# First layer: convolution tiles, step tables and their last SiLU one slot sooner in the engines' orders

## The diff under test

Stage A's convolution tiles and the two `dt` units move one slot forward in the lists of PE, ACT and DVE. `dt x0` goes from chunk 1's `F4` to its `F3`, each later tile into the slot that the tile before it held, and `x8` from chunk 3's `F2` to its `F1`, alone there. PE does one tile more in chunk 1 and one less in chunk 3. `xe` goes from `F4` to `F3` on ACT and from `F3` to `F2` on DVE, where it now stands ahead of `a3`, `Ores` and `sa`. SyncE's list is a copy of PE's. The work is the same, and so is its order within each engine's stage A; the numbers of the PSUM banks follow the new order of units.

```diff
         PE_ORDER = "e0 xa xb e1 gb a0 F1 a1 dx F2 yo d0 a2 Oss Oout d1 a3 F3 d2 st F4 d3 F5".split()
         PE_FILL = {(0, "F1"): "z0 z1", (0, "F2"): "z2 n0 n1", (0, "F3"): "z3 n2 n3 z4", (0, "F4"): "z5 z6", (0, "F5"): "z7",
-                   (1, "F2"): "b0 b1 b2 b3", (1, "F4"): "dt x0", (1, "F5"): "dT x1",
-                   (2, "F1"): "x2", (2, "F2"): "x3", (2, "F3"): "cs x4", (2, "F4"): "x5", (2, "F5"): "x6",
-                   (3, "F1"): "x7", (3, "F2"): "t3 x8"}
+                   (1, "F2"): "b0 b1 b2 b3", (1, "F3"): "dt x0", (1, "F4"): "dT x1", (1, "F5"): "x2",
+                   (2, "F1"): "x3", (2, "F2"): "x4", (2, "F3"): "cs x5", (2, "F4"): "x6", (2, "F5"): "x7",
+                   (3, "F1"): "x8", (3, "F2"): "t3"}
         ACT_ORDER = "e0 e1 a0 F0 Osq bd F1 a1 F2 a2 F6 a3 F3 F4 F5".split()
         ACT_FILL = {(0, "F1"): "z0 z1", (0, "F2"): "z2", (0, "F6"): "n0 n1", (0, "F3"): "z3 z4", (0, "F4"): "n2 n3 z5 z6", (0, "F5"): "z7",
-                    (1, "F2"): "b0 b1 b2 b3", (1, "F4"): "dt x0", (1, "F5"): "x1",
-                    (2, "F0"): "h0", (2, "F1"): "x2 h1 p1", (2, "F2"): "x3 h2", (2, "F3"): "cs x4 h3", (2, "F4"): "x5 h4", (2, "F5"): "we x6",
-                    (3, "F0"): "h5", (3, "F1"): "x7 h6", (3, "F2"): "x8 h7", (3, "F4"): "xe"}
+                    (1, "F2"): "b0 b1 b2 b3", (1, "F3"): "dt x0", (1, "F4"): "x1", (1, "F5"): "h0 x2",
+                    (2, "F0"): "h1", (2, "F1"): "x3 h2 p1", (2, "F2"): "x4 h3", (2, "F3"): "cs x5 h4", (2, "F4"): "x6 h5", (2, "F5"): "we x7",
+                    (3, "F0"): "h6", (3, "F1"): "x8 h7", (3, "F3"): "xe"}
         DVE_ORDER = "Oyg xa xb gb ce a0 F0 a1 F1 a2 F2 Orv a3 Ores F3 sa F4".split()
         DVE_FILL = {(0, "F0"): "gn", (0, "F1"): "z0 z1", (0, "F2"): "z2 n0 n1", (0, "F3"): "z3 n2 n3 z4", (0, "F4"): "z5 z6 z7",
-                    (1, "F1"): "b0 b1 b2 b3", (1, "F4"): "x0 dT",
-                    (2, "F0"): "x1", (2, "F1"): "p1 x2", (2, "F2"): "x3", (2, "F3"): "cs x4", (2, "F4"): "x5",
-                    (3, "F0"): "x6", (3, "F1"): "x7", (3, "F2"): "t3 x8", (3, "F3"): "xe", (3, "F4"): "wd"}
+                    (1, "F1"): "b0 b1 b2 b3", (1, "F3"): "x0", (1, "F4"): "dT x1",
+                    (2, "F0"): "x2", (2, "F1"): "p1 x3", (2, "F2"): "x4", (2, "F3"): "cs x5", (2, "F4"): "x6",
+                    (3, "F0"): "x7", (3, "F1"): "x8", (3, "F2"): "t3 xe", (3, "F4"): "wd"}
```

## The computation

```python
# layer 0, on 8 images of 1024 tokens x 512 channels
xn     = layernorm(groupnorm(x)) * ln_w + ln_b
zxbcdt = einsum('blc,dc->bld', xn, in_proj_w)        # z 1024, xBC 1152, dt 16 columns
xBC    = silu(causal_conv4(xBC) + conv1d_b)          # xh 1024, B 64, C 64
dt     = softplus(dt + dt_bias)
h      = h * exp(dt * A) + dt * xh (x) B             # a scan over the tokens, 16 heads
y      = h . C + D * xh
y      = rmsnorm(y * silu(z)) * rms_w
x      = x + relu(batchnorm(conv1x1(out_proj(y))))
# layer 1: linear attention, a router and 32 experts (the change does not touch it)
```

## Baseline

| | kernel before |
|---|---|
| median of three runs | 4540.18 us |
| the profiled execution's own time | 4538.06 us |
| its span in the profile | 4536.2 us |
| PE busy | 4007.8 us (88%) |
| DVE busy | 2786.4 us (61%) |
| ACT busy | 1687.8 us (37%) |
| POOL (GpSimd) busy | 820.9 us (18%) |
| PE busy from 700 to 1240 us, a stretch of the first layer | 521.76 of 540 us |
| DVE busy in the same stretch | 382.07 of 540 us |

### Profiler output for the unedited kernel

How to read it: one execution, slowest core, us unless ns; L and a number is a source line. 1 busy time by engine, 2 the same in 40 slices (tenths; PEclk the granted TensorE clock), 3 DMA queues, 4 the chain that set the end, 5 groups by cost and what they waited for, 6 DMA issues and landing times. The chain is left out here.

```text
span 4536.2 us, 55301 instructions
## 1 busy us (share of the span) xinstructions
PE 4007.8 (88%) x19160; PEld 2827.2 (62%) x19160; DVE 2786.4 (61%) x5240; ACT 1687.8 (37%) x2714; POOL 820.9 (18%) x985
## 2 busy tenths in 40 slices
PE   2699999999999999999958999999812999999998
PEld 1466666666666666666635666666512777777776
DVE  5576666777666777766635666666674554555553
ACT  1354444454444444444422222222101444444442
POOL 3121222121221212122110000000011122222221
PEclk9799999999999999999979999999855999999999
DMA  8222222322222222232120111111202454555543
GB/s 317 101 101 84 101 99 87 106 92 97 95 94 99 94 102 96 87 103 92 66 90 13 64 59 58 57 57 48 78 32 62 151 152 136 159 156 155 145 137 84
DMA packets 162511, 454.56 MB, mean 100 GB/s; under 512 B 21784, under 2 KB 24168, under 8 KB 161856
## 3 DMA queue, kind: packets, MB, share of 16 engines
q1 hardware_dynamic: 143824, 402.47, 25.4%
q0 software_dynamic: 18416, 48.55, 5.0%
HBM read 372.00 MB, written 79.44 MB: 100 GB/s over the span
## 5 line engine op out<-in xcount | busy, mean ns | idle before, releaser
L590 PE MATMUL ring<-xnh,wt 128*128 128x512 f32 x1152 | 486.9, 423 | 9.3 <-ACT xnh L737 6.5
L592 PE MATMUL ring<-xnh,wt 128*128 128x512 f32 x1152 | 461.4, 401 | 0.0
L591 PE MATMUL ring<-xnl,wt 128*128 128x512 f32 x1152 | 461.3, 400 | 0.0
L700 PE MATMUL ring<-wcf,yb 128*128 128x512 f32 x1024 | 457.7, 600 | 0.0
L929 DVE SCALAR_TENSOR_TENSOR cv<-raw,cw,cv 128x512 f32<-128x512 f32 x432 | 355.3, 822 | 97.2 <-ACT cv L773 81.7
L969 DVE TENSOR_TENSOR es<-es,gm 128x512 f32<-128x512 f32 x256 | 206.5, 812 | 310.4 <-ACT es L797 310.3
L1847 ACT CAST wdh<-wdr 128x1024 fp32r<-128x1024 f32 x176 | 184.2, 1048 | 470.8 <-PE psD L1832 289.2
L700 PEld LDWEIGHTS ring<-wcf,yb 128*128 128x128 f32 x1024 | 190.7, 191 | 215.8 <-issue 215.8
L1917 DVE TENSOR_TENSOR wdl<-wdr,wdh 128x1024 fp32r<-128x1024 f32 x176 | 215.2, 1224 | 178.0 <-ACT wdh L1847 178.0
L1945 DVE TENSOR_TENSOR al<-av,ah 128x512 fp32r<-128x512 f32 (+1 forms) x176 | 121.8, 692 | 326.5 <-ACT ah L1864 326.5
L590 PEld LDWEIGHTS ring<-xnh,wt 128*128 128x128 f32 x1152 | 223.3, 194 | 113.1 <-issue 50.4
(11 more groups left out here) (309 smaller groups left out, 8107.0 us busy)
## 6 DMA issues: line engine op xcount, KB each, us to landing
wt<-win_split SPq DMA_DIRECT2D x288, 512.0 KB, 3.2
wdr<-in_w_down SPq DMA_DIRECT2D x176, 512.0 KB, 3.8
wur<-in_w_up SPq DMA_DIRECT2D x32, 682.5 KB, 5.3
rows<-xrow SPq DMA_DIRECT2D x64, 272.0 KB, 2.1
gx<-in_x_ch SPq DMA_DIRECT2D x8, 2048.0 KB, 14.0
xc<-in_x_ch SPq DMA_DIRECT2D x16, 1024.0 KB, 5.0
xres<-in_x_tok SPq DMA_DIRECT2D x64, 256.0 KB, 3.7
tokens<-xres SPq DMA_DIRECT2D x64, 256.0 KB, 2.0
```

Source lines behind the costliest of these rows:

```text
L590: nc.tensor.matmul(out[:, :], wt[:, s, 0, q], xnh[:, i, :], start=(i == 0), stop=False)
L591: nc.tensor.matmul(out[:, :], wt[:, s, 0, q], xnl[:, i, :], start=False, stop=False)
L592: mm = nc.tensor.matmul(out[:, :], wt[:, s, 1, q], xnh[:, i, :], start=False, stop=(i == KC - 1))
L700: mm = nc.tensor.matmul(out[:, :], yb[:, d, :], wcf[:, d, :], start=(d == 0), stop=(d == NZ - 1))
```

## Timing with the edit

The kernel now needs 1.3% more time.

The changed kernel took 4594.74 us (median of four runs, 4592.90 to 4600.93) against 4539.97 for the kernel before (4533.74 to 4542.08): a ratio of 1.0126 over all runs, with an interval from 1.0112 to 1.014. By the medians it is 55 us slower. The profiled execution was the slowest of the four, 4600.93.

A forecast was written before the change was run, and what follows sets the result against it. TensorE was taken to bound the first layer, so only its waits counted: net 0 to 1.3 us more a block, likeliest 0.6, some 10 us in 15 blocks, giving 4550 us, range 4526 to 4564.

The forecast's parts named there:

- the waits that it named: TensorE's waits around a block's end: gb for sa 25.9 us, d3 for masked decay most of 19.3, a1 for xw 10.7.
- The chain to d3: Last chunk: ACT passes, tanh, xe and masked product in sequence make d3 start 4.7 us after a3.
- gb's wait for sa: Next block's start: the wait of 1.7 us, 25.9 in 15 blocks, shrinks but moves to d3.
- the step that failed: First layer: TensorE is busy 521.76 of 540 us with its work the same, so only its waits count.
- a1's wait for xw: Chunk 2: DVE starts about 0.8 us further behind PE after a second tile in chunk 1; wait grows by up to that.
- The way to the other side: Last chunk: ACT and DVE run fast enough that d3 waits no longer, gaining gb's 25.9 us: 4514; faster by over 0.2%: 0.24.

## Review

### Why the prediction was wrong

The forecast was 4550 us, 10 more than before; the time was 4594.74, 55 more. The direction was right, and so were the waits that it named; the lowered clock and the late load, which it left out, made most of the loss.

**The main cause.** VectorE's three products of the last convolution tile (xe) stand ahead of a3's masked product and ahead of the residual step Ores in the last chunk. TensorE's d3, its last step in a chunk, needs that masked product. gb, a0 and a1 are steps early in a chunk, and a block's first gb reads the last tile. With these products alone put back behind Ores, and all tiles and tables still one slot sooner, the kernel took 4536.9 us: without their new place there is no loss. In the kernel before, with the tiles where they were and xe alone moved, it took 4576.4, 34.6 more than without; the rest of the 55 us needs the moved tiles as well. The place costs in three ways that hang together: TensorE waits 3.4 us for d3's input at each block's end (1.2 or less before), the load of the next block's a0 rows is issued late, and TensorE's granted clock drops to half after the wait.

**The chain to d3: right.** The forecast added two ACT passes (1.3 us), the tanh of the tile (0.65), the three products (2.1) and the masked product (0.69) and let d3 start 4.7 us after a3. It started 4.8 us after a3. gb was to come after 7.4 to 8.0 us and came after 8.6; the step xb just ahead of it took 1.11 us at the low clock instead of 0.65.

**gb's wait for sa: right.** TensorE waited for VectorE's step sa before gb. This wait was to move to d3, and its 25.9 us went; d3's wait rose by 33.2 us (19.3 to 52.5).

**The clock: the step that failed.** The forecast counted the waits alone ("only its waits count") and held the durations of TensorE's own work fixed. They did not stay: with the same 19160 instructions its busy time grew by 33.6 us of the 62.9 us by which the profiled span grew. The single wait of 3.4 us and the shorter ones behind it are followed by a granted clock of 0.73, 0.50 and 0.75 in successive windows of 5 us. In the block of the kernel before that the forecast read, with idle spells of 1.20, 0.42 and 1.77 us, the clock stayed at 1.00; but that block was one of 4 in 15. Two blocks later in the same trace, spells of 1.19, 0.42 and 1.77 us were followed by a clock of 0.55 and 0.77, so the lowered clock stood in the trace before the forecast was made. Runs with matmuls of no use in the gap show the price. With the load of a0's rows issued early the kernel took 4580.0 us, and with 2.84 us of such matmuls per block added to it 4535.6, though d3 came as late as ever: 44.4 us of clock. The kernel before loses part of that as well; how much was not measured. The page "TensorE: Matmul & The Clock Gate" of the Trainium skill, in its section "HAM oscillation — how this bites in real kernels", describes a kernel whose wait for data throttles TensorE anew in each tile, so that the work after the wait starts at half rate. The traces here agree: slow projection matmuls follow every one of 15 block ends in the changed kernel (145 in all), 11 of 15 in the kernel before (91), and none with the gap filled.

**A wait that the forecast did not have: the load.** Ores ends later by as much as xe takes, SyncE stores its result first and then issues the load of a0's rows; in the changed kernel a0 waits 9.7 us for it, before it did not. With the load ahead of that store the kernel took 4580.0 us, 14.7 less than the changed kernel. With xe between a3 and Ores, d3 had its input as early as ever, but xb waited 29.7 us for Ores and a0 22.4 for the load, and the kernel took 4581.3.

**a1's wait for xw: right, but it did not matter.** VectorE was to start chunk 2 later because of the second tile in chunk 1, and TensorE's wait for VectorE's product xw before a1 was to grow by up to 0.8 us a block; it grew from 10.7 to 20.4 us, 0.6 a block. With the exchange of gb's wait for d3's (33.2 - 25.9 = 7.3 us) the waits that the forecast named grew by 17.0 us, inside its 0 to 1.3 us a block. With xe behind Ores it is the same 20.4 us, and the time is no longer than before.

**The way to the other side did not come about.** It asked that the last chunk's engines run fast enough for d3 not to wait longer, and named 4514 us. The tanh on ScalarE stands behind a3's two passes, and VectorE's next products stand behind the tanh, so the wait could not shrink.

What stays open: why the clock drops at 11 block ends of the kernel before and holds at 4, with idle spells that look alike.

### What to carry to other kernels

When work is moved forward in an in-order queue, ask what it now stands in front of: three products of 2.1 us, first read by gb 4.6 us after their end (1155.02 to 1159.66), were put ahead of two steps on which TensorE and a DMA load hung. Where TensorE is the bound, price its wait as the wait and also as the slower work behind it: here 29 us of longer waits came with 34 us of longer instructions. Two waits that are merged into one can cost far more than the wait that is added: gb's and d3's, 25.9 and 19.3 us, became one of 52.5, and the kernel lost 55. And read the granted clock at several block ends before the change, not at one: the one that was read kept its clock, and 11 of 15 did not.

### What the runs showed of the hardware that had not been expected

TensorE's useless work paid for itself: six matmuls a block that took 5.42 us and even held the next step back made the changed kernel 28.9 us faster (4594.7 to 4565.9). After d3's wait of 3.4 us the granted clock was 0.73, 0.50 and 0.75 in the windows from 1155 to 1170 us and 1.00 after that, so part of the cost lay in the next block's first chunk, 1.8 us a block, where nothing had been changed. Idle spells of the same lengths left the clock at 1.00 at one block end of the kernel before and took it to 0.55 at another.
